# A two-layer decoder on one core: the self-attention loop written out, the first router's softmax taken once, the gate applied later

**Profile.** How to read it: one execution, slowest core, us unless ns; L and a number is a source line. 1 busy time by engine, 2 the same in 40 slices (tenths; PEclk the granted TensorE clock), 3 DMA queues, 4 the chain that set the end, 5 groups by cost and what they waited for, 6 DMA issues and landing times. The chain is left out here.

```text
span 3606.4 us, 47336 instructions
## 1 busy us (share of the span) xinstructions
PE 3029.5 (84%) x15235; PEld 1932.1 (54%) x15235; DVE 2070.6 (57%) x3718; ACT 1448.6 (40%) x2759; POOL 1466.2 (41%) x1187
## 2 busy tenths in 40 slices
PE   6899899889768559598898888979985999999994
PEld 2343334334336445354455454546664888888884
DVE  5999899999964235465565555648972112111213
ACT  5767666767524112254444444536540111111110
POOL 4788778787833330222232222226752000000000
PEclk8999999999985689699999999989987999999997
DMA  6225413432300361022202222020013545544545
GB/s 207 69 73 142 140 46 100 141 122 59 104 7 18 110 204 43 15 56 54 53 8 52 55 54 52 7 67 2 25 47 142 195 166 192 200 170 161 192 171 186
DMA packets 279405, 352.35 MB, mean 98 GB/s; under 512 B 84611, under 2 KB 232127, under 8 KB 279183
## 3 DMA queue, kind: packets, MB, share of 16 engines
q1 hardware_dynamic: 265055, 317.96, 29.7%
q0 software_dynamic: 9888, 27.21, 2.0%
q10 hardware_dynamic: 4240, 4.20, 0.3%
HBM read 243.87 MB, written 104.80 MB: 97 GB/s over the span
## 5 line engine op out<-in xcount | busy, mean ns | idle before, releaser
L514 POOL TENSOR_TENSOR mb_drive<-mb_dtx,mb_b_rep 128x1024 f32<-128x1024 f32 x256 | 599.0, 2356 | 182.1 <-DVE mb_pD L437 78.9
L1695 DVE TENSOR_REDUCE at_nm_of<-at_pS 128x1 f32<-128x512 f32 (+3 forms) x768 | 408.7, 554 | 283.5 <-PE at_pS L1683 149.6
L816 PE MATMUL mb_pY<-mb_hc,ident 128*128 128x512 f32 x1024 | 507.9, 622 | 60.5 <-DVE mb_hc L448 60.1
L1763 ACT ACTIVATE at_e<-at_pE 128x512 f32<-128x512 f32 x576 | 325.5, 597 | 413.4 <-PE at_pE L1754 412.8
L2930 DVE TENSOR_TENSOR et_mT<-et_silu,et_pU 128x512 f32<-128x512 f32 (+1 forms) x160 | 100.4, 628 | 568.6 <-ACT et_silu L2904 568.6
L1771 POOL TENSOR_SCALAR_AFFINE_SELECT at_e<-at_e 128x256 f32<-128x256 f32 x256 | 156.2, 628 | 665.0 <-ACT at_e L1763 663.6
L2889 POOL DMA_INDIRECT t_y_tokens<-et_y,et_to x71 | 68.1, 959 | 758.2 <-DVE et_y L2934 669.4
L816 PEld LDWEIGHTS mb_pY<-mb_hc,ident 128*128 128x128 f32 x1024 | 192.2, 197 | 337.9 <-issue 183.3
L2904 ACT ACTIVATE et_silu<-et_pG 128x512 f32<-128x512 f32 (+1 forms) x160 | 87.9, 549 | 706.7 <-PE et_pU L2956 675.4
L1683 PE MATMUL at_pS<-at_kT,at_qT 64*128 64x512 f32 (+3 forms) x768 | 309.7, 452 | 66.3 <-DVE at_nm_of L1695 62.3
L2956 PE MATMUL et_pG<-et_hT,et_wg 128*128 128x256 f32 (+1 forms) x1280 | 289.9, 372 | 40.6 <-issue 33.1
(11 more groups left out here) (412 smaller groups left out, 5172.4 us busy)
## 6 DMA issues: line engine op xcount, KB each, us to landing
t_h_sorted<-blank SPq DMA_DIRECT2D x13, 4160.0 KB, 21.9
et_wg<-in_t_wgT SPq DMA_DIRECT2D x40, 1024.0 KB
et_wu<-in_t_wuT SPq DMA_DIRECT2D x40, 1024.0 KB
et_wd<-in_t_wdT SPq DMA_DIRECT2D x40, 1024.0 KB
mb_b_rep<-mb_rows SPq DMA_DIRECT2D x64, 512.0 KB, 6.4
mb_c_rep<-mb_rows SPq DMA_DIRECT2D x64, 512.0 KB, 5.0
eu_w<-in_t_w SPq DMA_DIRECT2D x39, 256.0 KB
t_h_sorted<-blank SPq DMA_DIRECT2D x2, 4290.0 KB, 22.0
```

The source lines that it names most:

```text
L514: nc.gpsimd.tensor_tensor(drive[G % RINGS][:, :, :], dtx[:, m, :].unsqueeze(1).to_broadcast([P, 2, CH]), b_rep[:, 2 * j:2 * j + 2, :], ALU ...
L816: last = nc.tensor.matmul(pY[:, :], K.ident[:, :], hc[G % RINGS][:, k, :], start=False, stop=(j == PAIRS - 1 and k == 1))
L1695: nc.vector.tensor_reduce(nm_of[:, w0 // 512, a, qb:qb + 1], pS[a][:, 0:w1 - w0], axis=AX.X, op=ALU.max, negate=True).then_inc(s_max, 1)
L1763: nc.scalar.activation(e[g % NE][:, a, :], pE[a][:, :], ACT.Exp).then_inc(s_ex, 1)
```

**Starting point.**

| | us |
|---|---|
| median of 3 runs (lowest, highest) | 3606.14 (3597.64, 3607.76) |
| profiled execution, its span | 3608.14, 3606.4 |
| exponentials of self-attention, first and last start | 1501.8 to 2397.2 |
| scatters of the expert units, first and last start | 1232.48 to 1325.63 |
| 1060 to 1225 (routing): TensorE busy, granted clock | 115.98, 0.57 |
| 1225 to 1345 (units): DMA share, GB/s | 0.68, 205 |
| 1365 to 1430 (projection): TensorE busy, granted clock | 65.00, 1.00 |

**Reference program.**

```python
logits = hs @ router_w + router_b
probs = softmax(logits)                          # over 8 experts
idx = argmax(probs)
gate = take_along_axis(probs, idx[:, None])
out = gate * (hs @ expert_w[idx] + expert_b[idx])
...
q = (x @ wq.T).reshape(N, H, L, d)               # rows of 16 numbers; k and v alike
scores = einsum('nhld,nhmd->nhlm', q, k) / sqrt(d)
scores = where(causal, scores, -inf)
wei = einsum('nhlm,nhmd->nhld', softmax(scores), v).reshape(N, L, H * d)
out = wei @ wo.T
```

**Modification.** Self-attention is written out for all 32 tiles on every engine; the blank rows for the second mixture are written in 30 pieces, one ahead of each tile, where there were 8. Some counting semaphores go. In routing, the choice of the expert goes by comparing the logits with their largest, the exponential is taken once for all tokens at the end and turned into gates that stay on the chip, the running counts are kept for each of the four token blocks, two matmuls in place of five make the places, and the context product is issued ahead of the logits rather than among them. In the expert units the weights are loaded on ScalarE's queue, and VectorE takes over the copy of the turned rows. The gate multiplies where the projection stage adds the rows.

```diff
@@ routing, VectorE @@
+            def best(ch):
+                now = slice(ch * TC, (ch + 1) * TC)
                 eng.wait_ge(s_L, ch + 1)
...
+                nc.vector.tensor_tensor(is_top[:, :, :], logit[:, now, :], top[:, now].unsqueeze(2).to_broadcast([P, TC, NE]),
+                                        ALU.is_equal).then_inc(s_is, 1)
...
+                for t in range(TC):
+                    eng.wait_ge(s_sofar, ch * TC + t + 1)
+                    out = now[:, t + 1, :] if t < TC - 1 else then[:, 0, :]
+                    nc.vector.tensor_tensor(out, now[:, t, :], pick[:, t, :], ALU.add).then_inc(s_sofar, 1)
+            def gates():
+                eng.wait_ge(s_top, NCH)
+                nc.vector.tensor_tensor(logit[:, :, :], logit[:, :, :], top[:, :].unsqueeze(2).to_broadcast([P, NT, NE]),
+                                        ALU.subtract).then_inc(s_below, 1)
+            def invert():
+                eng.wait_ge(s_e, 1)
+                nc.vector.tensor_reduce(total[:, :], logit[:, :, :], axis=AX.X, op=ALU.add).then_inc(s_total, 1)
+                eng.wait_ge(s_total, 1)
+                nc.vector.reciprocal(K.gate[:, :], total[:, :]).then_inc(s_gate, 1)
@@ routing, ScalarE: once per chunk before, once after the last chunk now @@
-                nc.scalar.activation(e[ch % 2][:, :, :], behind[:, :, :], ACT.Exp).then_inc(s_e, 1)
+            nc.scalar.activation(logit[:, :, :], logit[:, :, :], ACT.Exp).then_inc(s_e, 1)
@@ routing, TensorE @@
-                if n <= NCH:
-                    products(n)
+                if n < NCH:
+                    product(n)
+                if 1 <= n <= NCH:
+                    logits(n - 1)
...
+                nc.tensor.matmul(out[:, 0:TC * NE], before[:, :], flat(chosen[ch % 2]), start=True, stop=False)
+                nc.tensor.matmul(out[:, 0:TC * NE], ones[:, :], flat(sofar[ch % 2]), start=False, stop=True).then_inc(s_A, 1)
@@ expert units: the weights leave SyncE's queue for ScalarE's @@
-                eng.wait_ge(s_tp, i + 1)
-                if i >= 2:
-                    eng.wait_ge(s_o, i - 1)
-                nc.scalar.copy(hT[i % 2][:, :, :], pT[i % 2][:, :, :]).then_inc(s_hT, 1)
+                q = i % BUFS
+                if i >= BUFS:
+                    eng.wait_ge(s_o, i - BUFS + 1)
+                x = eng.value_load(table["expert"][0:1, i:i + 1], min_val=0, max_val=NE - 1)
+                eng.dma_start(w[q][:, :, :], io["t1_w"][bass.ds(x, 1), :, :].rearrange("a (k p) n -> p (a k) n", p=P)).then_inc(s_w[q], 16)
@@ expert units, VectorE @@
+            def turned(i):
...
+                nc.vector.tensor_copy(hT[i % 2][:, :, :], pT[i % 2][:, :, :]).then_inc(s_hT, 1)
...
-                nc.vector.tensor_scalar(y[q][:, :], pY[q][:, :], h[q][:, D:D + 1], None, ALU.mult).then_inc(s_y, 1)
+                nc.vector.tensor_copy(y[q][:, :], pY[q][:, :]).then_inc(s_y, 1)
@@ projection, VectorE @@
-            nc.vector.tensor_tensor(rows(K.resid, i), rows(K.resid, i), y[i][:, :, :], ALU.add).then_inc(s_add, 1)
+            for t in range(TC):
+                row = K.resid[:, i * TC + t, :]
+                nc.vector.scalar_tensor_tensor(row, y[i][:, t, :], K.gate[:, i * TC + t:i * TC + t + 1], row, ALU.mult, ALU.add).then_inc(s_add, 1)
@@ self-attention, SyncE @@
-            with eng.Fori(0, LOOPS) as j:
-                for x in range(FULL, FULL + TURN):
-                    sync(eng, j * TURN + x, x)
-                eng.dma_start(blanks[:, bass.ds(j * each, each), :], many.to_broadcast([P, each, ROW])).then_inc(s_blanks, 16)
-            for i in range(EDGE, NT):
+            for i in range(FULL, NT):
+                fill_rows(K, eng, K.h_sorted, i - FULL, NT - FULL, s_blanks)
                 sync(eng, i, i, **flags(i))
@@ self-attention, TensorE; VectorE, ScalarE and GpSimd alike @@
-            for i in range(FULL):
-                tensor(eng, i, i, 0, i // 2 + 1, before=i > 0)
-            with eng.Fori(0, LOOPS) as j:
-                for x in range(FULL, FULL + TURN):
-                    tensor(eng, j * TURN + x, x, j + x // TURN, j * (TURN // 2) + (x // 2 + 1))
-            for i in range(EDGE, NT):
-                tensor(eng, i, i, i // TURN, i // 2 + 1, **flags(i))
+            for i in range(NT):
+                tensor(eng, i, i, i // TURN, i // 2 + 1, before=i > 0, **flags(i))
```

More of the change, by code:

```diff
@@ L59, in n_positive @@
     return not isinstance(n, int) or n > 0
[L62 to L80, removed]
 class Kernel:
@@ L90, in __init__ @@
         self.iota8 = self.sb(ctx, "iota8", [P, 8])
[L93 to L96, removed]
+        self.gate = self.sb(ctx, "gate", [P, NT])
         self.minus_half = self.sb(ctx, "minus_half", [P, TC])
@@ L148, in statistics @@
         after(eng, self.s_stats, i, TC)
-        eng.sem_inc(self.K.held_vector)
         for t in range(TC):
@@ L944, in _context_and_route @@
         rows_ = [sb(f"rows{q}", [P, TC, ROW]) for q in range(RB)]
[L945 to L948, removed]
+        logit, top = sb("logit", [P, NT, NE]), sb("top", [P, NT])
+        total, is_top, hit, key = sb("total", [P, NT]), sb("is_top", [P, TC, NE]), sb("hit", [P, TC, NE]), sb("key", [P, TC])
         chosen = [sb(f"chosen{q}", [P, TC, NE]) for q in range(2)]
-        added = sb("added", [P, NE])
-        sofar = [sb(f"sofar{q}", [P, NE]) for q in range(2)]
+        sofar = [sb(f"sofar{q}", [P, TC, NE]) for q in range(2)]
         place, picked = sb("place", [P, TC, NE]), sb("picked", [P, TC, NE])
@@ L965, in _context_and_route @@
         s_xp, s_xv, s_h2, s_L, s_logit, s_zero = (sem(n) for n in ("xp", "xv", "h2", "L", "logits", "zero"))
-        s_top, s_behind, s_e, s_total, s_hit, s_key, s_chosen, s_added, s_sofar, s_row = (
-            sem(n) for n in ("tops", "behinds", "e", "totals", "hits", "keys", "chosen", "addeds", "sofar", "row"))
+        s_top, s_is, s_hit, s_key, s_chosen, s_sofar, s_row, s_below, s_e, s_total, s_gate = (
+            sem(n) for n in ("tops", "is", "hits", "keys", "chosen", "sofar", "row", "below", "e", "totals", "gates"))
         s_picked, s_slotf, s_slot, s_table = (sem(n) for n in ("pickeds", "slotfs", "slots", "table"))
@@ L1027, in add @@
                 nc.vector.tensor_tensor(R[:, ch * TC:(ch + 1) * TC, :], R[:, ch * TC:(ch + 1) * TC, :], pO[:, :, :], ALU.add).then_inc(s_res, 1)
-            def below(ch):
+            def best(ch):
+                now = slice(ch * TC, (ch + 1) * TC)
                 eng.wait_ge(s_L, ch + 1)
-                nc.vector.tensor_tensor(logit[:, :, :], pL[:, 0:TC * NE].rearrange("p (t e) -> p t e", e=NE),
+                nc.vector.tensor_tensor(logit[:, now, :], pL[:, 0:TC * NE].rearrange("p (t e) -> p t e", e=NE),
@@ L1032, in below @@
                                         router_b[:, :].unsqueeze(1).to_broadcast([P, TC, NE]), ALU.add).then_inc(s_logit, 1)
                 eng.wait_ge(s_logit, ch + 1)
-                nc.vector.tensor_reduce(top[:, :], logit[:, :, :], axis=AX.X, op=ALU.max).then_inc(s_top, 1)
+                nc.vector.tensor_reduce(top[:, now], logit[:, now, :], axis=AX.X, op=ALU.max).then_inc(s_top, 1)
                 eng.wait_ge(s_top, ch + 1)
-                if ch > 0:
-                    eng.wait_ge(s_e, ch)
@@ L1047, in choose @@
+                eng.wait_ge(s_is, ch + 1)
+                nc.vector.tensor_tensor(hit[:, :, :], is_top[:, :, :], downto[:, :].unsqueeze(1).to_broadcast([P, TC, NE]),
+                                        ALU.mult).then_inc(s_hit, 1)
                 eng.wait_ge(s_hit, ch + 1)
                 nc.vector.tensor_reduce(key[:, :], hit[:, :, :], axis=AX.X, op=ALU.max).then_inc(s_key, 1)
-                eng.wait_ge(s_total, ch + 1)
-                nc.vector.reciprocal(rows_[q][:, :, D], total[:, :]).then_inc(s_row, 1)
+            def choose(ch):
+                pick, now, then = chosen[ch % 2], sofar[ch % 2], sofar[(ch + 1) % 2]
@@ L1053, in choose @@
                                         ALU.is_equal).then_inc(s_chosen, 1)
-                nc.vector.tensor_copy(rows_[q][:, :, D + 3], token[:, ch * TC:(ch + 1) * TC]).then_inc(s_row, 1)
+                nc.vector.tensor_copy(rows_[ch % RB][:, :, D + 3], token[:, ch * TC:(ch + 1) * TC]).then_inc(s_row, 1)
                 eng.wait_ge(s_chosen, ch + 1)
-                nc.vector.tensor_reduce(added[:, :], pick[:, :, :].rearrange("p t e -> p e t"), axis=AX.X, op=ALU.add).then_inc(s_added, 1)
-                eng.wait_ge(s_added, ch + 1)
-                nc.vector.tensor_tensor(sofar[(ch + 1) % 2][:, :], sofar[ch % 2][:, :], added[:, :], ALU.add).then_inc(s_sofar, 1)
+                for t in range(TC):
[11 more added lines that the diff above has]
+                nc.vector.reciprocal(K.gate[:, :], total[:, :]).then_inc(s_gate, 1)
             def slots_of(ch):
@@ L1088, in _ @@
             nc.vector.memset(before[:, :], 1.0).then_inc(s_set, 1)
-            nc.vector.memset(sofar[0][:, :], 0.0).then_inc(s_zero, 1)
```

(112 more changed lines are left out.)

**Estimate beforehand.** The prediction took stages to run one after another, each counting by itself, with TensorE setting self-attention's pace. Self-attention, routing and expert units gave 3606 - 52 - 11 - 6 = 3537 us, range 3508 to 3570.

**After the run.** New time over old: 0.9642, so faster.

The changed kernel takes 3474.28 us (median of 4 runs, 3471.08 to 3482.54) against 3606.13 before: a ratio of 0.9642 by the means, 95% interval 0.9619 to 0.9666. That is 129 us less by the means and 132 by the medians. The profiled execution took 3471.08 us with a span of 3469.3.

A forecast was written before the change was run, and what follows sets the result against it.

The forecast's parts named there:

- self-attention 52 us: Self-attention: writing the loop out removes six jumps back and changes almost nothing else in a tile, minus 52 us.
- routing 11: Routing: minus 12 us over eight chunks, less 1 us for the one softmax at the end.
- the expert units 6: Expert units: two queues can only tighten the order of loads, minus 6 us.
- six stops of TensorE: Self-attention: stops with nothing shown that TensorE waits for, 49.4 us in all, read as the loop's jump back.
- The price of 8.7 us: Self-attention: net cost of one jump, from a round of 115.45 us against four tiles at 106.7.
- The fear on the other side: Self-attention: longer code stops once every two tiles, 122 us against 69 saved, 3659 us; slower by over 0.3%: chance 0.04.
- 1.5 us in a chunk together: Routing: estimated gain for each of eight chunks from exponential leaving the loop and product not awaiting turned rows, minus 12 us.
- only one wait of TensorE: Routing: TensorE waits 5.6 us over seven chunks for the turned rows before the context product.
- the 64.0 us: Routing: ScalarE's wait before the exponential over seven chunks, mostly slack, since it would next wait for VectorE's shift.
- A DMA share of 0.68: Expert units: DMA busy 0.68 over about 96 us, so a second queue can only tighten the order of loads.
- the gate, now multiplied in: Gathering: costs VectorE a few tenths of a microsecond per chunk in a stage that TensorE fills, so nothing.

**Why the prediction was right in direction and too small.**

The forecast was 3537 us with a range of 3508 to 3570; the kernel takes 3474.28 us, 63 us less. The direction and the main cause were right, and three terms of the sum were too small: self-attention 52 us where it gave 68.3, routing 11 where it gave 39.9, the expert units 6 where they gave 15.4. That is 55 of the 63 us. The step that failed most is that of routing. The rest lies within what stages of unchanged work differ by from trace to trace, 8 us in the Mamba stage and 19 behind self-attention.

**The main cause is the loop of self-attention.** It was forecast that six stops of TensorE, of 7 to 9 us and with nothing shown that it waits for, are the loop's jumps back and go when the loop is written out. They are: with the loops written out and nothing else changed, the kernel takes 3533.59 us against 3601.04 of the kernel before, run again beside it: a ratio of 0.9814, about 67 us less. Self-attention goes from 895.4 us (885.4 in another trace of the same loops) to 827.5, against 827.1 in the full change.

**The size of a jump was off: 52 us for six, where it was 64.4 in that trace and 59.9 in another of the same loops, and the stage gave 68.3.** The price of 8.7 us came from one round of four tiles, 115.45 us, less twice a pair of tiles of 53.36. That pair held a tile of 26.32 us, run at a granted clock of 0.93, so two such tiles were charged to the round. But the round held only one (26.37 us); the other of that kind, just behind the jump, ran at full clock and took 24.77. This lowered the price of the jump. Tile against like tile, a jump cost 10.7 us, and 10.0 in the other trace. The fear on the other side, that straight code would stop as often as the loop, did not come true: no matmul of that stage is left waiting more than 0.4 us without a cause that the profile shows.

The Trainium skill (Runtime: NRT & Kernel Launch, section Instruction fetch mechanics) says that a taken branch whose target is not in the engine's small window of code makes it fetch that code by DMA before it goes on. The runs agree with it: in each of the six stops two packets of 16 KB pass on a DMA queue of the kind "instruction", and the jump costs 10.0 to 10.7 us while a fill of blank rows keeps DMA busy (239 GB/s in the first stop) and 8.2 us when the fill is in small pieces. With the loops written out such packets pass too, 47 of them in the stage, and nothing stops. What the packets hold, and for which engine, no trace tells, and no run writes out the loop of one engine alone.

**Routing was forecast at minus 11 us and gave 39.9: the largest miss.** Routing takes its tokens in eight chunks. The product moved ahead of the logits and the exponential taken once were put at 1.5 us in a chunk together, and for the order only one wait of TensorE was counted, 0.9 us in a chunk ahead of the context product. That wait is only the start. With the logits among its blocks the product took 6.3 us from first block to last, and VectorE's addition, on which the next layer norm and so the next chunk hang, waited 6.5 us in each of six chunks. That wait of VectorE, 39.2 us in all, is the cost that the forecast left out. With the product moved ahead and nothing else changed, VectorE waited 1.8 us in a chunk, routing fell from 179.0 to 151.9 us and the kernel to 0.9922 of before. Two things show in this gain: nothing of another chunk lies inside the product any more, and TensorE's mean granted clock in the chunks rose from 0.59 to 0.66, and to 0.70 in the whole change. How much each of the two gave, and why the clock rose, no run separates. In the changed kernel one product took 1.89 us at a granted clock of 1.00 and the next 3.62 at 0.50. The forecast had the clock nowhere.

The exponential was judged right: the 64.0 us for which ScalarE waited ahead of it were slack. With the context product put back among the logits in the changed kernel, the single softmax and the shorter places bring 6.8 us in routing, 0.85 us a chunk, less than the 1.28 us of the table load ahead of each GELU in the trace of before. The Trainium skill (ScalarE activation tables: per-element evaluation and per-set limits, section What a function is on this engine) puts two functions of different sets one table load of 1283 ns apart; the trace agrees, with 1.28 us for each of them.

**The units were forecast at minus 6 us and gave 15.4.** A DMA share of 0.68 was read as DMA near its limit, so that a second queue could only tighten the order. The limit was the one queue of SyncE, which sent off both loads: in 99 us it waited 4.2 us for buffers. With the rows alone it waited 31.0 us in 84. With the weights put back on its queue in the changed kernel, the units took 113.3 us again and the kernel 3494.39. The Trainium skill (Trainium Kernel Development and Optimization, section Key Constraints) says that queues of several engines share the same DMA engines and that using more of them saves only the time of issuing; the trace agrees: by an estimate from the times just given, over 39 units, SyncE's own time for a unit fell from 2.4 us with both loads to 1.4 with the rows alone, and the second queue was worth 13.5 us of the stage.

**A small miss:** the gate, now multiplied in where the projection stage adds the experts' rows, was put at nothing. From the first normalise of that stage to the first exponential of self-attention it took 161.1 to 161.7 us in the four traces without it and 162.3 to 164.0 in the three with it, about 2 us more. VectorE's addition of a chunk went from one instruction of 1.22 us to four of 0.48. No run changes the gate alone.

**Open:** what lies behind self-attention took 1209 to 1213 us in the three traces with self-attention looped and 1194 to 1204 in the four with it written out. Its work is the same, one trace each is too few, and no run tells why.

**What to carry to other kernels.**

A stop of TensorE with no releaser in the profile that comes back once a round of a loop can be the price of the jump; measure it by setting a tile with it against a tile of the same kind and clock without it, and then try the loop written out. Price an order of instructions not by the wait at its head but by the time at which the consumer's last input is done, and ask what else lies between first and last. A queue whose engine hardly ever waits for a free buffer may itself be the bottleneck at a DMA share of 0.7; move one of its loads to another queue and see.

**What was not expected of the hardware.**

One jump back cost 8.2 us with the fill in pieces of 1040 KB and 10.0 to 10.7 us with one of 4160 KB, 30 to 40% of a tile of 27 us, and TensorE, VectorE, ScalarE and GpSimd stood nearly idle in the stop. Instruction packets pass in straight code as well and stop nothing there. And shorter waits came with a higher clock: in routing TensorE's granted clock went from 0.59 to 0.66 with the order of its work changed alone, and to 0.70 with the single exponential and the shorter places too.
